# One pipeline of 32 tiles for constants, norms, projections and index products

## The chip, the cores and the metric

One core of one Trainium2 chip. The metric is the device time of one execution in microseconds, from the slowest (here the only) core. A second number is the span in the profile, from the first to the last instruction of the profiled execution.

## What is computed

A layer of attention and a layer of feed-forward, over x of 2 batches, 2048 tokens and 256 features, in float32. Attention has 16 heads of 16 and, beside them, an index of 4 heads of 64 that picks for each token the 128 tokens that it may attend to. The reference, cut:

```python
x = x + attn(layernorm(x)); x = x + ffn(layernorm(x))
# attn, with x normalised
qkv = (x @ w_qkv.T).reshape(b, s, 3, H, DK)
q, k, v = _rope(qkv[:, :, 0]), _rope(qkv[:, :, 1]), qkv[:, :, 2]
qi = (x @ w_qi.T).reshape(b, s, HI, DI)
ki, wi = x @ w_ki.T, x @ w_wi.T
dots = jnp.einsum('bthd,bsd->bths', qi, ki)
idx_scores = (jax.nn.relu(dots) * wi[:, :, :, None]).sum(axis=2)
...
_, top_idx = jax.lax.top_k(masked_scores, K)
scores = jnp.where(allow[:, None], q·k / sqrt(DK), -inf)
out = softmax(scores) · v @ w_o.T
```

## The kernel before

The program runs in five stretches with a barrier of all engines, and a clearing of semaphores by SyncE (`clear`, L425), behind each: constants (L1460 to L1491), `prepare` for batch 1, `prepare` for batch 0, `attention` for both batches (L433), `feed_forward` (L1115).

The constants: GpSimd makes the identities `identf` and `identb`, the diagonal `hide` and `sign`; VectorE fills V with ones (L1487) and a row of ones, which SyncE copies 16 times into the last three rows of K99 (L1468); woT and tables are loaded.

`prepare` (L174) takes one batch, 16 tiles of 128 tokens. VectorE takes the spreads of all 16 tiles (bn_stats L277, bn_aggr L280), ScalarE one square root (L341), VectorE one reciprocal and 16 normalisations (L282, L285). Then comes a loop over tiles i. TensorE turns tile i + 1 of x (`turn`, L376), multiplies tile i by the weights of q, k, v and wi (`project`, L386; q and k into pA, v and wi into pB) and turns the parts of tile i - 3 (`turn_parts`, L397). ScalarE copies the turned tile into xnT (L345), takes V and wi (L349, L351), and writes the first and the second of three bfloat16 parts of the rotated q and k (L355, L359). VectorE rotates q and k (`rope`, L296 to L298) and copies turned parts to `stage` (L306). GpSimd adds the two halves of the rotation (rot, L322) and subtracts the parts (rem, L330; lo, L335). Every engine takes its instructions in the written order and waits by semaphores; `split` has three slots. Behind the loop come 12 index products (qi twice and ki once, for each group of four tiles, L419), which ScalarE takes (L367). SyncE stores parts by groups (L252), qi by groups (L261), and for batch 1 all of V and kiT (L258, L263); with batch 0 it loads the keys of the first two groups behind the stores of the groups 1 and 2 (L246).

`attention` begins with loads of qi (L584) and of Q (L568). None of its code, and none of `feed_forward`, is touched by the change.

Of the kernel before, what the change touches and what calls it, by code (L numbers as in the profile page):

```python
# [17 lines left out]
KEYS_FIRST = 2  # L18
P = 128
# [154 lines left out]
def prepare(nc, b, x, w, tabs, consts, keep, scratch):  # L174
# [3 lines left out]
    qkD, qiD, wi = qkD[b], qiD[b], wi[:, b * NT:(b + 1) * NT, :]  # L178
    now = KEYS_FIRST if b == 0 else 0
    identf, identb = consts  # L180
    with ExitStack() as ctx:
        sb = lambda n, s, d: ctx.enter_context(nc.sbuf_tensor(f"{n}_{b}", s, d))
        ps = lambda n, s, d: ctx.enter_context(nc.psum_tensor(f"{n}_{b}", s, d))
        sems = []

        def sem(n):
            sems.append(ctx.enter_context(nc.semaphore(f"{n}_{b}")))
            return sems[-1]

        xn = sb("xn", [P, NT, D], FP32)  # L190
        stats = sb("stats", [P, NT, 6], FP32)
        mv = sb("mv", [P, NT, 2], FP32)
        sd = sb("sd", [P, NT], FP32)
        rstd = sb("rstd", [P, NT], FP32)
        eps = sb("eps", [P, 1], FP32)
        xnT = sb("xnT", [P, KD, S], FP32)
# [13 lines left out]
        pT = [ps(f"pT{k}", [P, KD, P], FP32) for k in range(2)]  # L210
# [3 lines left out]
        x_in = [sem(f"x_in{g}") for g in range(NG)]  # L214
# [7 lines left out]
        qi_out, k_in, spilled = [sem(f"qi_out{k}") for k in range(2)], sem("k_in"), sem("spilled")  # L222

        wide = lambda a, i: a[:, i % 3, :].rearrange("p (h d) -> p h d", d=DK)
        parts = lambda i: split[:, i % 3, :].rearrange("p (h s d) -> p h s d", s=PARTS, d=DK)

        with nc.Block() as block:

            @block.sync
            def _(sp):  # L230
                xb = x.rearrange("(b t p) d -> b p t d", b=B, p=P)
                for g in range(NG):
                    sp.dma_start(xn[:, g * GT:(g + 1) * GT, :], xb[b, :, g * GT:(g + 1) * GT, :]).then_inc(x_in[g], 16)
                sp.dma_start(wqkv[:, :, 0:3 * D], w["qkvT"].rearrange("(k p) n -> p k n", p=P)).then_inc(w_in, 16)
                sp.dma_start(wqkv[:, :, 3 * D:], w["wiT"].rearrange("(k p) n -> p k n", p=P)).then_inc(w_in, 16)
                for a, t in zip((cos, sin, nsin), tabs):
                    sp.dma_start(a[:], t).then_inc(tab_in, 16)
                sp.dma_start(wqi[:], w["qiT"].rearrange("(k p) n -> p k n", p=P)).then_inc(wi_in, 16)
                for c in range(2):
                    sp.dma_start(wki[:, :, c * DI:(c + 1) * DI], w["kiT"].rearrange("(k p) n -> p k n", p=P)).then_inc(wi_in, 16)  # L240

                def load_keys(g):

                    sp.wait_ge(stored[g % 2], 32 * (g // 2 + 1))
                    for r, part in enumerate(K_SLOTS):
                        sp.dma_start(K99[r * DK:(r + 1) * DK, :, g * GW:(g + 1) * GW],  # L246
                                     qkD[1].rearrange("(h s d) t -> s d h t", s=PARTS, d=DK)[part][:, :, g * GW:(g + 1) * GW]).then_inc(k_in, 16)

                for g in range(NG):
                    sp.wait_ge(staged, 2 * GT * (g + 1))  # L250
                    for c in range(2):
                        sp.dma_start(qkD[c].rearrange("(hp p) t -> p hp t", p=2 * PARTS * DK)[:, :, g * GW:(g + 1) * GW],  # L252
                                     stage[:, g % 2, c]).then_inc(stored[g % 2], 16)
                    if 1 <= g <= now:
                        load_keys(g - 1)
                if b:
                    sp.wait_ge(v_taken, 2 * NT)
                    sp.dma_start(vD, V[:]).then_inc(spilled, 16)  # L258
                for g in range(NG):
                    sp.wait_ge(index_taken, 3 * (g + 1))  # L260
                    sp.dma_start(qiD[:, :, g * GW:(g + 1) * GW], qi[:, g % 2]).then_inc(qi_out[g % 2], 16)  # L261
                if b:
                    sp.dma_start(kiD, kiT[:]).then_inc(spilled, 16)  # L263
                    sp.wait_ge(spilled, 32)
                else:
                    sp.wait_ge(k_in, 16 * len(K_SLOTS) * now)
                for k in range(2):
                    sp.wait_ge(qi_out[k], 16 * (NG // 2))
                    sp.wait_ge(stored[k], 32 * (NG // 2))

            @block.vector
            def _(dve):
                dve.memset(eps[:], EPS).then_inc(eps_set, 1)
                for i in range(NT):
                    if i % GT == 0:
                        dve.wait_ge(x_in[i // GT], 16)
                    dve.bn_stats(out=stats[:, i, :], in_=xn[:, i, :]).then_inc(stats_done, 1)  # L277
                for i in range(NT):
                    dve.wait_ge(stats_done, i + 1)
                    dve.bn_aggr(out=mv[:, i, :], in_=stats[:, i, :]).then_inc(mv_done, 1)  # L280
                dve.wait_ge(sd_done, 1)
                dve.reciprocal(rstd[:], sd[:]).then_inc(rstd_done, 1)  # L282
                dve.wait_ge(rstd_done, 1)
                for i in range(NT):
                    dve.tensor_scalar(xn[:, i, :], xn[:, i, :], mv[:, i, 0:1], rstd[:, i:i + 1], ALU.subtract, ALU.mult).then_inc(xn_done, 1)  # L285
                dve.wait_ge(tab_in, 16 * len(tabs))

                def rope(i):
# [3 lines left out]
                    bc = lambda t, n: t[:, i, :].unsqueeze(1).to_broadcast([P, 2 * H, n])  # L292
# [15 lines left out]
                for i in range(NT + 3):  # L308
                    if i < NT:
                        rope(i)  # L310
                    if i >= 3:
                        take_parts(i - 3)

            @block.gpsimd
            def _(pool):
                for i in range(NT + 2):
                    if i < NT:
# [5 lines left out]
                    if 1 <= i <= NT:  # L323
# [14 lines left out]
            def _(act):  # L338
                act.wait_ge(mv_done, NT)
                act.wait_ge(eps_set, 1)  # L340
                act.activation(sd[:], mv[:, :, 1], ACT.Sqrt, bias=eps[:, 0:1]).then_inc(sd_done, 1)  # L341
                for i in range(NT + 2):
                    if i < NT:
                        act.wait_ge(turned, i + 1)
                        act.activation(xnT[:, :, i * P:(i + 1) * P], pT[i % 2][:], ACT.Copy).then_inc(xT_done, 1)  # L345
                    if 1 <= i <= NT:
                        k = i - 1
                        act.wait_ge(qkv_done, k + 1)
                        act.activation(V[:, k, 0:H * VW].rearrange("p (h d) -> p h d", d=VW)[:, :, 0:DK],  # L349
                                       pB[k % 2][:, 0:D].rearrange("p (h d) -> p h d", d=DK), ACT.Copy).then_inc(v_taken, 1)  # L350
                        act.activation(wi[:, k, :], pB[k % 2][:, D:D + HI], ACT.Copy).then_inc(v_taken, 1)  # L351
                        act.wait_ge(rot_done, k + 1)
                        if k >= 3:
                            act.wait_ge(split_turned, 2 * (k - 2))
                        act.activation(parts(k)[:, :, 0, :], wide(rot, k), ACT.Copy).then_inc(hi_done, 1)  # L355
                    if i >= 2:
# [3 lines left out]
                banks = pA + pB  # L360
                for n in range(3 * NG):
                    g, m = n // 3, n % 3
                    act.wait_ge(index_done, n + 1)
                    if m == 0 and g >= 2:
                        act.wait_ge(qi_out[g % 2], 16 * (g // 2))
                    dst = kiT[:, g * GW:(g + 1) * GW] if m == 2 else qi[:, g % 2, m, :]
                    act.activation(dst, banks[n % 4][:], ACT.Copy).then_inc(index_taken, 1)  # L367

            @block.tensor
            def _(pe):  # L370
                def turn(i):
                    pe.wait_ge(xn_done, i + 1)
                    if i >= 2:
                        pe.wait_ge(xT_done, i - 1)
                    for k in range(KD):
                        mm = pe.transpose(pT[i % 2][:, k, :], xn[:, i, k * P:(k + 1) * P], identf[:])  # L376
                    mm.then_inc(turned, 1)

                def project(i):
# [4 lines left out]
                    for dst, c0, c1 in ((pA, 0, 2 * D), (pB, 2 * D, 3 * D + HI)):  # L384
                        for k in range(KD):
                            mm = pe.matmul(dst[i % 2][:, 0:c1 - c0], xnT[:, k, i * P:(i + 1) * P], wqkv[:, k, c0:c1],  # L386
# [3 lines left out]
                def turn_parts(i):  # L390
                    pe.wait_ge(lo_done, i + 1)
                    for c in range(2):
                        if i >= 1:
                            pe.wait_ge(staged, 2 * (i - 1) + c + 1)
                        for hp in range(H // 2):
                            c0 = (c * (H // 2) + hp) * 2 * PARTS * DK
                            mm = pe.transpose(pS[c][0:2 * PARTS * DK, hp, :], split[:, i % 3, c0:c0 + 2 * PARTS * DK], identb[:])  # L397
                        mm.then_inc(split_turned, 1)

                turn(0)  # L400
                pe.wait_ge(w_in, 32)
                for i in range(NT + 3):
                    if i + 1 < NT:
                        turn(i + 1)
                    if i < NT:
                        project(i)
                    if i >= 3:
                        turn_parts(i - 3)
                pe.wait_ge(wi_in, 48)
                pe.wait_ge(t_done, 3 * NT)  # L410
                pe.wait_ge(v_taken, 2 * NT)
                banks = pA + pB
                for n in range(3 * NG):
                    g, m = n // 3, n % 3
                    if n >= 4:
                        pe.wait_ge(index_taken, n - 3)
                    for k in range(KD):
                        lhs = wki[:, k, :] if m == 2 else wqi[:, k, m * P:(m + 1) * P]
# [1110 lines left out]
```

## Time and profile before

| what | value |
|---|---|
| time of the runs shown | 2384.3 us median of 3 (2376.99 to 2386.39) |
| the profiled execution | 2382.54 us, span 2380.8 us, mean granted clock 0.888 |
| busy share: TensorE, VectorE, ScalarE, GpSimd | 78%, 58%, 65%, 25% |
| DMA queue of SyncE | 80048 packets, 78.48 MB, 17.5% of 16 engines |

The shares are means over five stretches that differ. A term for a stretch has to be read from that stretch, between its first and last instruction.

### The profile page before, as it was taken

How to read it: one execution, taken by the hardware profiler on the slowest of the kernel's cores; microseconds unless marked ns; L12 is line 12 of the kernel's file. 1: busy time of each engine (PE TensorE's matmuls, PEld its weight loads, DVE VectorE, ACT ScalarE, POOL GpSimd, SP SyncE). 2: the span in 40 equal slices, each digit the busy share in tenths (PEclk: the TensorE clock that was granted, in tenths of full speed). 3: DMA queues.
4: the chain of work that ended last, by engine and by line, in shares of the span. 5: the costliest groups of instructions: out<-in, count | busy, mean ns of one | idle time of the engine just before them, and what ended most of it. 6: DMA issues, size and time to landing. Idle time of an engine off the chain costs nothing. (4 is left out here: it accounts for less than half of the span.)

```text
span 2380.8 us, 28219 instructions
## 1 busy us (share of the span) xinstructions
PE 1867.4 (78%) x9164; PEld 701.4 (29%) x9164; DVE 1388.6 (58%) x3173; ACT 1543.5 (65%) x2874; POOL 590.4 (25%) x738
## 2 busy tenths in 40 slices
PE   3858547778888887887886777788888789986997
PEld 2525212222222222332222223222322233333333
DVE  4525166886788787832232796788687760006345
ACT  1324388886777788556885886778688736654442
POOL 2718133433333430010210443344232000000000
PEclk9979756888988999998998888999899999998998
DMA  2255832011001100032225103000300000002002
GB/s 69 83 176 113 135 41 41 3 23 30 3 3 22 27 15 9 1 48 36 29 30 85 34 3 39 12 5 1 48 1 1 1 19 1 1 9 81 0 0 71
DMA packets 80197, 80.30 MB, mean 34 GB/s; under 512 B 8704, under 2 KB 76544, under 8 KB 79664
## 3 DMA queue, kind: packets, MB, share of 16 engines
q1 hardware_dynamic: 80048, 78.48, 17.5%
q8 instruction: 73, 1.20, 0.2%
q14 instruction: 76, 0.62, 0.1%
HBM read 49.31 MB, written 28.57 MB: 33 GB/s over the span
## 5 line engine op out<-in xcount | busy, mean ns | idle before, releaser
L710 DVE CUSTOM_DVE_ANT_0 work<-ring,work 128x1024 bf16<-128x1024 f32 (+7 forms) x768 | 670.7, 909 | 278.3 <-PE ring L1054 275.2
L852 ACT ACTIVATE prob<-ring 128x1024 f32<-128x1024 f32 (+3 forms) x640 | 555.3, 889 | 368.3 <-PE ring L983 367.2
L982 PE MATMUL ring<-Q,K 99*128 99x512 bf16 (+3 forms) x1280 | 471.5, 376 | 84.5 <-ACT prob L852 41.7
L1054 PE MATMUL ring<-K,Q 96*128 96x512 bf16 (+3 forms) x1264 | 364.9, 379 | 150.4 <-DVE mx L710 45.8
L983 PE MATMUL ring<-maskT,hide 128*128 128x512 fp8e4 (+3 forms) x1280 | 468.4, 374 | 0.0
L819 POOL TENSOR_TENSOR sc<-sc,relu 128x512 f32<-128x512 f32 (+3 forms) x234 | 262.4, 1122 | 590.6 <-DVE relu L699 358.7
L998 PE MATMUL pO<-prob,V 128*32 128x512 f32 (+3 forms) x2560 | 317.3, 570 | 21.7 <-ACT prob L852 21.4
L927 ACT ACTIVATE unread<-sc,small 128x256 fp8e4<-128x256 f32 (+14 forms) x240 | 301.2, 1255 | 7.8
L982 PEld LDWEIGHTS ring<-Q,K 99*128 99x128 bf16 x1280 | 131.6, 103 | 354.9 <-ACT prob L852 136.0
L1054 PEld LDWEIGHTS ring<-K,Q 96*128 96x128 bf16 x1264 | 91.9, 100 | 489.1 <-DVE mx L710 179.3
L972 PE MATMUL ring<-kiT,qi_t 64*128 64x512 f32 (+3 forms) x624 | 177.1, 648 | 35.6 <-DMA qi_t<-qi_scratch 11.1
L699 DVE TENSOR_SCALAR relu<-ring,wi 128x512 f32<-128x512 f32 (+3 forms) x234 | 150.9, 673 | 57.8 <-PE ring L972 57.5
L983 PEld LDWEIGHTS ring<-maskT,hide 128*128 128x128 bf16 x1280 | 133.2, 104 | 103.9 <-issue 26.1
L902 ACT ACTIVATE small<-small 128x1 f32<-128x1 f32 x270 | 104.3, 386 | 47.0 <-POOL small L804 39.0
L798 POOL TENSOR_SCALAR small<-small 128x2 f32<-128x2 f32 x30 | 7.3, 244 | 494.6 <-ACT unread L925 494.6
L733 DVE RECIPROCAL rsum<-pX 128x16 f32<-128x16 f32 x32 | 8.2, 258 | 183.1 <-PE pX L1020 182.0
L998 PEld LDWEIGHTS pO<-prob,V 128*32 128x32 f32 x2560 | 52.0, 111 | 147.2 <-issue 96.6
L825 POOL TENSOR_TENSOR sc<-sc,tables 128x512 f32<-128x512 f32 (+3 forms) x78 | 87.5, 1122 | 6.1
L1400 PE MATMUL pW<-hT,w 128*128 128x512 f32 x192 | 88.3, 602 | 0.5 <-ACT h L1327 0.5
L699 DVE TENSOR_SCALAR sc<-ring,wi 128x512 f32<-128x512 f32 (+3 forms) x78 | 52.8, 677 | 60.0 <-PE ring L972 59.4
L903 ACT ACTIVATE small<-small 128x1 f32<-128x1 f32 x270 | 79.4, 294 | 8.7
L972 PEld LDWEIGHTS ring<-kiT,qi_t 64*128 64x128 f32 x624 | 52.4, 204 | 106.3 <-issue 45.5
(165 smaller groups left out, 2167.1 us busy)
## 6 DMA issues: line engine op xcount, KB each, us to landing
qk_parts<-stage SPq DMA_DIRECT2D x16, 768.0 KB, 7.5
K<-qk_parts SPq DMA_DIRECT2D x48, 256.0 KB, 11.1
Q<-qk_parts SPq DMA_DIRECT2D x48, 256.0 KB, 10.6
xn<-x_dram SPq DMA_DIRECT2D x8, 512.0 KB, 5.5
qi_scratch<-qi SPq DMA_DIRECT2D x8, 512.0 KB, 3.0
xg<-x_dram SPq DMA_DIRECT2D x8, 512.0 KB, 4.2
x_scratch<-xg SPq DMA_DIRECT2D x8, 512.0 KB, 3.1
x<-x_scratch SPq DMA_DIRECT2D x8, 512.0 KB, 6.0
```

The source lines that it names most:

```text
L699: dve.tensor_scalar(relu[:, n % 4, 0:w] if h else sc[:, u % 2, k0:k0 + w], ring[slot][:, a, 0:w], 0.0, wi[:, u, h:h + 1], ALU.max, ALU.mul ...
L710: dve.tensor_tensor_reduce(out=junk[:, c % 2, 0:w], in0=view(key, w), in1=bias[:, k * PW:k * PW + w], scale=1.0, scalar=-3.0e38, op0=ALU.a ...
L819: pool.tensor_tensor(part, part, relu[:, a % 4, 0:w], ALU.add).then_inc(summed, 1)
L852: act.activation(prob[:, (2 * n + p) % 4, :, c0:GW], ring[slot][:, :, c0:GW], ACT.Exp, scale=float(DK) ** -0.5).then_inc(taken["exp"], 1)
L902: link(act.activation(at[:], v[:], ACT.Identity, bias=curve[:, 1:2], scale=curve[:, 0:1]))
L927: ins = act.activation(above[:, 0:n] if k == COUNTS - 1 else off, scores, ACT.Sign, bias=minus_t[:, 0:1], accum_out=f[:, u % 2:u % 2 + 1], ...
L972: mm = pe.matmul(r[:, a, 0:w], qi[rows, u % 2, hp, :], kiT[rows, k0:k0 + w], start=True, stop=True)
L982: pe.matmul(r[:, a, c0:GW], keys(g, h, j * P, P), Q99[g % 2][:, h, c0:GW], start=True, stop=False)
L983: mm = pe.matmul(r[:, a, c0:GW], hide[:], maskT[g % 2][:, j, c0:GW], start=False, stop=True)
L998: mm = pe.matmul(pO[32 * q:32 * q + 32, c0:GW], V[:, j, h * VW:h * VW + 32], prob[:, (2 * n + q // 2) % 4, q % 2, c0:GW], start=(j == 0), ...
L1054: mm = pe.matmul(r[:, c // 512, 0:cw], Q99[g % 2][0:KR, h, t * P:(t + 1) * P], (first_keys[:, h, :] if u == NT else keys(g, h, k * PW + c, ...
L1400: mm = pe.matmul(pW[q][:], w1[:, k, q * P:(q + 1) * P], hT[:, k, cols], start=(k == 0), stop=(k == KD - 1))
```

## The change

`prepare` is called once, for both batches, and holds the constants too. Its loop has 32 tiles: batch 1 first, then batch 0.

- Norms go by groups of four tiles. `spreads(g)` and `normalise(g)` of the first two groups stand ahead of the loop, those of group g = i // 4 + 2 in it, behind tile i with i % 4 = 0 and 2; ScalarE's square root stands behind tile i % 4 = 1. `stats`, `mv`, `sd` and `rstd` hold two groups.
- An index product of group g stands behind the turn in each of the tiles 4g + 4, 4g + 5 and 4g + 6, and ScalarE takes it at the end of its tile. It uses the two banks `pT` in turns with the turned x; `xnT` holds two groups.
- Parts are turned four tiles late (`LAG`), and `split` has four slots.
- Fills of the constants and of V are GpSimd's; the row of ones lies in `qi`, and the first copy into `qi` waits until the 16 loads of it are through.
- SyncE loads the first x, then the weights, and the rest behind; x of batch 0 by groups as tiles of batch 1 are turned; V and kiT of batch 1 are stored by groups, and later copies into them wait for the stores.

```diff
-def prepare(nc, b, x, w, tabs, consts, keep, scratch):
+def prepare(nc, x, w, tabs, ranks, consts, keep, scratch):
...
+    batch = lambda i: B - 1 - i // NT
...
-        split = sb("split", [P, 3, 2 * H * PARTS * DK], BF16)
+        split = sb("split", [P, LAG, 2 * H * PARTS * DK], BF16)
...
+        def index_at(i):
+
+            g, m = divmod(i - GT, GT)
+            return (g, m) if 0 <= g < NGB and m < 3 else None
...
                 for g in range(NGB):
+                    b, k = batch(g * GT), g % NG
+                    if g < NG:
+                        sp.wait_ge(turned, GT * (g + 1))
+                        load_x(g + NG)
+                        sp.wait_ge(v_taken, 2 * GT * (g + 1))
+                        sp.dma_start(vD[:, k * GT:(k + 1) * GT, :], V[:, k * GT:(k + 1) * GT, :]).then_inc(v_out[k], 16)
+                    sp.wait_ge(index_taken, 3 * (g + 1))
+                    sp.dma_start(qiD[b][:, :, k * GW:(k + 1) * GW], qi[:, g % 2]).then_inc(qi_out[g % 2], 16)
...
+                    if 0 <= g - NG - 1 < KEYS_FIRST:
+                        load_keys(g - NG - 1)
...
-                for i in range(NT + 3):
-                    if i < NT:
+                spreads(0)
+                normalise(0)
+                spreads(1)
+                normalise(1)
+                dve.wait_ge(tab_in, 16 * len(tabs))
+                for i in range(NTB + LAG):
+                    if i < NTB:
                         rope(i)
-                    if i >= 3:
-                        take_parts(i - 3)
+                    if i >= LAG:
+                        take_parts(i - LAG)
+                    g = i // GT + 2
+                    if g < NGB and i % GT == 0:
+                        spreads(g)
+                    if g < NGB and i % GT == 2:
+                        normalise(g)
...
+                pool.memset(V[:], 1.0).then_inc(const_done, 1)
...
+                deviations(0)
+                deviations(1)
+                act.wait_ge(const_done, 5)
+                for i in range(NTB + GT):
...
+                    if index_at(i):
+                        take_index(i)
+                    if i % GT == 1 and i // GT + 2 < NGB:
+                        deviations(i // GT + 2)
...
+                def bank(key):
+
+                    n = use[key]
+                    if n >= 2:
+                        before = uses[n - 2]
+                        if before[0] == "turn":
+                            pe.wait_ge(xT_done, before[1] + 1)
+                        else:
+                            pe.wait_ge(index_taken, 3 * before[1] + before[2] + 1)
+                    return pT[n % 2]
...
-                for i in range(NT + 3):
-                    if i + 1 < NT:
+                for i in range(NTB + LAG):
+                    if i + 1 < NTB:
                         turn(i + 1)
-                    if i < NT:
+                    if index_at(i):
+                        if i == GT:
+                            pe.wait_ge(wi_in, 48)
+                        index(i)
+                    if i < NTB:
                         project(i)
-                    if i >= 3:
-                        turn_parts(i - 3)
+                    if i >= LAG:
+                        turn_parts(i - LAG)
```

TensorE, the end of the loop over batch 1 before (pT holds the turned x, pA and pB the projections, pS the turned parts):

```order
L376 MATMUL pT_1<-identf,xn 128x128 x2
L386 MATMUL pA_1<-wqkv,xnT 128x512 x2
L386 MATMUL pB_1<-wqkv,xnT 128x260 x2
L397 MATMUL pS_1<-identb,split 96x128 x16
L386 MATMUL pA_1<-wqkv,xnT 128x512 x2
L386 MATMUL pB_1<-wqkv,xnT 128x260 x2
L397 MATMUL pS_1<-identb,split 96x128 x64
L419 MATMUL pA_1<-xnT,wqi 128x512 x4
L419 MATMUL pB_1<-xnT,wki 128x512 x2
```

and in the loop now, three tiles of four:

```order
L470 MATMUL pT<-identf,xn 128x128 x2
L479 MATMUL pT<-xnT,wqi 128x512 x2
L489 MATMUL pA<-wqkv,xnT 128x512 x2
L489 MATMUL pB<-wqkv,xnT 128x260 x2
L500 MATMUL pS<-identb,split 96x128 x16
L470 MATMUL pT<-identf,xn 128x128 x2
L479 MATMUL pT<-xnT,wki 128x512 x2
L489 MATMUL pA<-wqkv,xnT 128x512 x2
L489 MATMUL pB<-wqkv,xnT 128x260 x2
L500 MATMUL pS<-identb,split 96x128 x16
L470 MATMUL pT<-identf,xn 128x128 x2
L489 MATMUL pA<-wqkv,xnT 128x512 x2
```

The products have moved from behind the loop to a place between a turn and a projection, into the banks of the turned x.

VectorE, the start of a `prepare` before:

```order
L273 MEMSET eps 128x1
L277 BN_STATS stats<-xn 128x6 x16
L280 BN_AGGR mv<-stats 128x2 x16
L282 RECIPROCAL rstd<-sd 128x16
L285 TENSOR_SCALAR xn<-xn,mv,rstd 128x256 x16
L296 TENSOR_TENSOR t_1<-pA_1,cos 128x512
```

and now, in the loop, the tiles i % 4 = 0, 1 and 2:

```order
L344 COPY stage<-pS 96x8x128 x2
L311 BN_STATS stats<-xn 128x6 x4
L314 BN_AGGR mv<-stats 128x2 x4
L334 TENSOR_TENSOR t<-pA,cos 128x512
L335 TENSOR_TENSOR t<-pA,nsin 128x256
L336 TENSOR_TENSOR t<-pA,sin 128x256
L344 COPY stage<-pS 96x8x128 x2
L334 TENSOR_TENSOR t<-pA,cos 128x512
L335 TENSOR_TENSOR t<-pA,nsin 128x256
L336 TENSOR_TENSOR t<-pA,sin 128x256
L344 COPY stage<-pS 96x8x128 x2
L320 RECIPROCAL rstd<-sd 128x4
```

Spreads and normalisations by four now stand between the rotations and the copies of parts.

SyncE's queue, the end of the second `prepare` before:

```order
L252 DMA qk_parts<-stage 96x8x512 x2
L246 DMA K<-qk_parts 16x16x512 x6
L252 DMA qk_parts<-stage 96x8x512 x2
L261 DMA qi_scratch<-qi 256x1x512 x4
L227 UNCONDITIONAL_BRANCH
L429 ISA x33
```

and now (the last row of each is the clearing of semaphores):

```order
L290 DMA qk_parts<-stage 96x8x512 x2
L274 DMA K<-qk_parts 16x16x512 x6
L285 DMA qi_scratch<-qi 256x1x512
L290 DMA qk_parts<-stage 96x8x512 x2
L243 UNCONDITIONAL_BRANCH
L525 ISA x49
```

One store of qi is left there, ahead of the last stores of parts, and there are more semaphores to clear.

## Rows read from the trace of the kernel before

**Rows 1.** Busy time in two stretches: us, engines (instructions), clock, DMA share, GB/s.

```profile
0.00:270.60 270.60, 179.51 (x928) 106.36 (x928) 113.49 (x262) 77.68 (x187) 113.39 (x108) 0.91 0.43 115
270.60:2380.80 2110.20, 1687.88 (x8236) 594.99 (x8236) 1275.15 (x2911) 1465.87 (x2687) 477.01 (x630) 0.88 0.15 23
```

**Rows 2.** Timeline of SyncE's queue: start, length, engine, line, what, count.

```profile
0.72 0.45 SPq L1464 DMA_DIRECT2D woT<-oT_dram  x1
...
7.79 11.15 SPq L1468 DMA_DIRECT2D K<-ones  x16
21.59 2.04 SPq L233 DMA_DIRECT2D xn<-x_dram  x4
...
270.62 0.59 SPq L584 DMA_DIRECT2D qi_t<-qi_scratch  x1
```

**Rows 3.** Timeline of all engines, two tiles in the first loop.

```profile
87.19 1.09 PE L397 MATMUL pS<-identb,split 128*96 128x128 bf16 x16 [1.17 <-POOL split L335]
...
88.07 0.20 PEld L376 LDWEIGHTS pT<-identf,xn 128*128 128x128 f32 x2
...
90.07 1.04 PE L386 MATMUL pB<-wqkv,xnT 128*128 128x260 f32 x4
...
91.92 0.20 PEld L376 LDWEIGHTS pT<-identf,xn 128*128 128x128 f32 x2
...
92.42 1.27 DVE L306 COPY stage<-pS 96x1024 bf16<-96x1024 bf16 x2
92.58 1.26 POOL L322 TENSOR_TENSOR rot<-t 128x512 f32<-128x512 f32 x1 [1.59 <-DVE t L298]
...
95.53 0.37 ACT L345 ACTIVATE xnT<-pT 128x256 f32<-128x256 f32 x1
...
96.13 1.09 PE L397 MATMUL pS<-identb,split 128*96 128x128 bf16 x16 [1.17 <-POOL split L335]
```

**Rows 4.** Busy time in a stretch of the loop and in the second drain.

```profile
75.00:90.00 15.00, 12.67 (x81) 7.86 (x80) 8.65 (x17) 6.43 (x17) 12.69 (x12) 1.00 0.30 83
...
226.00:244.00 18.00, 12.34 (x92) 9.26 (x92) 9.04 (x16) 4.08 (x10) 10.63 (x10) 0.72 1.08 173
```

**Rows 5.** Timeline, index products behind the first loop.

```profile
122.00 1.88 PE L419 MATMUL pB<-xnT,wqi 128*128 128x512 f32 x4
...
122.20 0.60 ACT L367 ACTIVATE kiT<-pB 128x512 f32<-128x512 f32 x1 [1.12 <-PE pB L419]
...
123.72 1.88 PE L419 MATMUL pA<-xnT,wqi 128*128 128x512 f32 x4
```

**Rows 6.** Timeline, norms and first four projections of batch 1.

```profile
25.62 5.90 DVE L277 BATCH_NORM_STATS2 stats<-xn 128x6 f32<-128x256 f32 x16 [3.89 <-DMA xn<-x_dram]
...
31.44 1.15 DVE L280 BATCH_NORM_AGGREGATE mv<-stats 128x2 f32<-128x6 f32 x16
...
33.25 5.26 DVE L285 TENSOR_SCALAR xn<-xn,mv,rstd 128x256 f32<-128x256 f32 x16
...
34.88 3.78 PE L386 MATMUL pA<-wqkv,xnT 128*128 128x512 f32 x4
...
38.45 1.34 PE L386 MATMUL pB<-wqkv,xnT 128*128 128x260 f32 x4
...
49.26 1.04 PE L386 MATMUL pB<-wqkv,xnT 128*128 128x260 f32 x4
```

**Rows 7.** Attention's line 720 on VectorE (min/median/max ns), and timelines at 318 us.

```profile
L720 DVE TENSOR_SCALAR mrem<-mx x16: 174/175/1205, 298.7 to 1438.4; 128x16 f32<-128x16 f32 x16
...
318.24 1.21 DVE L720 TENSOR_SCALAR mrem<-mx 128x16 f32<-128x16 f32 x1
...
318.15 1.26 POOL L825 TENSOR_TENSOR sc<-sc,tables 128x512 f32<-128x512 f32 x1
```

**Rows 8.** SyncE's queue, and DMA rate from 240 to 270 us in slices of 0.75.

```profile
229.04 0.88 SPq L252 DMA_DIRECT2D qk_parts<-stage  x2
...
GB/s 107 124 128 107 126 128 102 130 127 108 161 206 276 380 388 389 388 343 270 123 139 382 183 0 0 0 0 188 388 123 0 0 0 0 235 390 74 0 0 0
```

More of the change, by code:

```diff
@@ L18 @@
 KEYS_FIRST = 2
+LAG = 4
 P = 128
@@ L221, in prepare @@
         stored = [sem(f"stored{k}") for k in range(2)]
-        qi_out, k_in, spilled = [sem(f"qi_out{k}") for k in range(2)], sem("k_in"), sem("spilled")
+        qi_out = [sem(f"qi_out{k}") for k in range(2)]
+        k_in = sem("k_in")
+        v_out, ki_out = [sem(f"v_out{g}") for g in range(NG)], [sem(f"ki_out{g}") for g in range(NG)]
         wide = lambda a, i: a[:, i % 3, :].rearrange("p (h d) -> p h d", d=DK)
-        parts = lambda i: split[:, i % 3, :].rearrange("p (h s d) -> p h s d", s=PARTS, d=DK)
+        parts = lambda i: split[:, i % LAG, :].rearrange("p (h s d) -> p h s d", s=PARTS, d=DK)
+        column = lambda i: slice(i % (2 * GT) * P, (i % (2 * GT) + 1) * P)
+        def index_at(i):
+            g, m = divmod(i - GT, GT)
+            return (g, m) if 0 <= g < NGB and m < 3 else None
+        use, uses = {("turn", 0): 0}, [("turn", 0)]
+        for i in range(NTB + GT):
+            for key in [("turn", i + 1)] * (i + 1 < NTB) + [("index",) + (index_at(i) or ())] * (index_at(i) is not None):
+                use[key] = len(uses)
+                uses.append(key)
         with nc.Block() as block:
@@ L273, in _, with spreads, normalise @@
                 dve.memset(eps[:], EPS).then_inc(eps_set, 1)
[L274 to L286, printed above, removed]
+                dve.memset(ones, 1.0).then_inc(ones_set, 1)
+                def spreads(g):
+                    dve.wait_ge(x_in[g], 16)
+                    if g >= 2:
+                        dve.wait_ge(xn_done, GT * (g - 1))
+                    for i in range(g * GT, (g + 1) * GT):
+                        dve.bn_stats(out=stats[:, i % (2 * GT), :], in_=xn[:, i % NT, :]).then_inc(stats_done, 1)
+                    for i in range(g * GT, (g + 1) * GT):
+                        dve.wait_ge(stats_done, i + 1)
+                        dve.bn_aggr(out=mv[:, i % (2 * GT), :], in_=stats[:, i % (2 * GT), :]).then_inc(mv_done, 1)
+                def normalise(g):
+                    c = slice(g % 2 * GT, (g % 2 + 1) * GT)
+                    dve.wait_ge(sd_done, g + 1)
+                    dve.reciprocal(rstd[:, c], sd[:, c]).then_inc(rstd_done, 1)
+                    dve.wait_ge(rstd_done, g + 1)
+                    for i in range(g * GT, (g + 1) * GT):
+                        k = i % (2 * GT)
+                        dve.tensor_scalar(xn[:, i % NT, :], xn[:, i % NT, :], mv[:, k, 0:1], rstd[:, k:k + 1], ALU.subtract, ALU.mult).then_inc(xn_done, 1)
                 def rope(i):
@@ new lines, in take_index @@
+                def take_index(i):
+                    g, m = index_at(i)
+                    n, k = 3 * g + m, g % NG
+                    act.wait_ge(index_done, n + 1)
+                    if m == 0:
+                        if g < 2:
+                            act.wait_ge(ones_out, 16 * H)
+                        else:
+                            act.wait_ge(qi_out[g % 2], 16 * (g // 2))
+                    if m == 2 and g >= NG:
+                        act.wait_ge(ki_out[k], 16)
+                    dst = kiT[:, k * GW:(k + 1) * GW] if m == 2 else qi[:, g % 2, m, :]
+                    act.activation(dst, pT[use["index", g, m] % 2][:], ACT.Copy).then_inc(index_taken, 1)
@@ L344, in _ @@
+                deviations(0)
+                deviations(1)
+                act.wait_ge(const_done, 5)
+                for i in range(NTB + GT):
+                    if i < NTB:
                         act.wait_ge(turned, i + 1)
-                        act.activation(xnT[:, :, i * P:(i + 1) * P], pT[i % 2][:], ACT.Copy).then_inc(xT_done, 1)
-                    if 1 <= i <= NT:
+                        if i >= 2 * GT and i % GT == 0:
+                            act.wait_ge(index_done, 3 * (i // GT - 1))
+                        act.activation(xnT[:, :, column(i)], pT[use["turn", i] % 2][:, 0:D].rearrange("p (k q) -> p k q", q=P), ACT.Copy).then_inc(xT_done, 1)
+                    if 1 <= i <= NTB:
```

183 lines of the change are left out of this document (77 added, 106 removed).

## Prediction

> **What bounds the kernel now.** I read the windows by stage first. Attention's first instruction comes at 270.6 us, and attention and feed-forward take the other 2110.2 us [rows 1]. Their code is the same word for word, they stand behind a barrier at which all engines meet, and they find the same data in the same places. So each microsecond by which that first instruction moves is a microsecond of the span, and only the first 270.6 us are to be worked out.
>
> SyncE's queue, in order of time, shows their stretches: constants until 21.59, when the first rows of x are asked for, then two preparations, one behind the other [rows 2].
>
> The instructions of one stretch of the loop show what closes it. Call P the moment at which a tile's projection is done; here P = 90.07 + 1.04 = 91.11. VectorE rotates, GpSimd starts at P + 1.47 its three instructions in a row (rot, rem, lo), ScalarE is through to the next copy of xT at 95.90, P + 4.79. TensorE's own work from one turn of x to the next is 91.92 - 88.07 = 3.85 us, yet two tiles take 96.13 - 87.19 = 8.94, since every second tile it waits 1.17 for GpSimd's lo before it may turn parts [rows 3]. The clock stays at 2.4 GHz in spite of that wait (1.00); in the drain, where waits are longer, its mean is 0.72, a mixture of that level and 1.2 GHz [rows 4]. The index products come only after the loop, each 123.72 - 122.00 = 1.72 us on TensorE [rows 5].
>
> **The change, part by part.** I follow the moment at which attention may start.
>
> *Start.* The first load is issued near 0.72 instead of 21.59 and lands 4.03 us later, as 25.62 - 21.59 [rows 2, 6]: 4.75. Four tiles' spreads are a quarter of 5.90 and of 1.15, 1.8 us; square root and reciprocal take what lies between 32.59 and 33.25, 0.7; four normalisations are a quarter of 5.26, 1.3 [rows 6]. The first group is done at 8.5. ScalarE copies the first xT only behind the second group's square root, 2.2 later (10.7), and the copy takes 0.4 [rows 3]: 11.1. The second group must have landed by 8.5; if it waits as long again as the first did, that is up to 4 us more, otherwise nothing. The first projection runs at 1.2 GHz as before, 38.45 + 1.34 - 34.88 = 4.91 [rows 6], so the first P moves from 39.79 to 16.0. The next three took until 50.30, 10.5 us [rows 6]; spreads of the third group now stand between two rotations, 0.5. **Fourth projection done: 27.0.**
>
> *Hidden at the start.* V's fill moves to GpSimd. At the rate of rot, 1.26 us for 512 columns [rows 3], 4592 columns take 11.3 us; ScalarE needs them at 10.7, so 0 to 3 us, and I take 0, since a fill reads nothing. The sixteen loads of ones go behind the weights on SyncE, at 0.70 each [rows 2]: with eleven issues ahead they end near 20, and the first copy of a product, which now waits for them, comes after 30. The second batch's x is asked for some 20 us before it is needed. The stores of V and kiT, once at the end, go out under the loop, where the DMA engines are 0.30 busy [rows 4]; without that cover they would stand in the tail.
>
> *Loop.* With parts turned four tiles late, lo has one more tile's time, and the 1.17 goes. TensorE is next: 28 tiles at 3.85, 107.8 us, and 21 of the 24 products at 1.72, 36.1 (the last three fall in the drain). Is ScalarE in time? It now takes a product, 0.60 [rows 5], ahead of each xT: P + 4.79 + 0.60 = P + 5.4. TensorE asks for that xT at P + 0.81 + 3.85 + 1.72 = P + 6.4 where the tile between has a product, and at P + 4.66 where it has none (then nothing was taken, and xT comes at P + 4.79). So no stall of note: **170.9**.
>
> *A new wait in the loop.* Spreads and normalisations of six groups now run beside GpSimd, which was idle in both stretches of norms before. What that does is shown in attention: a VectorE instruction of 128x16, 0.17 us in the median, took 1.21 at 318.24, until GpSimd's instruction of 318.15 ended at 319.41 [rows 7]. Normalisations are such instructions, from SBUF into SBUF. They begin when rotation and copies end, P + 2.6 (93.69 - 91.11) [rows 3], while GpSimd is busy from P + 1.5 to P + 5.0. Unhindered they end at P + 4.3; if each finds GpSimd at work, the first waits out rem, the second lo, and then GpSimd has nothing before the next rotation: P + 6.5. The next rotation is due at P + 3.85, so it is 0.4 to 2.7 late; of that 1.0 fits into the gap between 5.4 and 6.4 above. Stall 0 to 1.6 for each of six groups, 0 to 10 us; I take 7, nearer the end that [rows 7] shows. **Last projection done: T = 178.**
>
> A rule says more of this. The Trainium skill, SBUF — State Buffer, "Who interferes with whom", has VectorE and GpSimd share a pair of ports as an exclusive lock, the loser standing still for the whole instruction, and counts tensor_scalar among those that can take it, but not a VectorE instruction with one SBUF input outside the two-port modes. By that rule bn_stats would wait for nothing, and the sum would be the one above. No row of this kernel has bn_stats beside GpSimd. By rows alone its price is 0 or a wait of up to two GpSimd instructions for each group, of which the gap takes all but 0.5: 0 to 3 us, and I take 0.
>
> *Drain and end.* The last group's stores but one, the keys of one group (six loads) and the last group's stores are issued in this order in both kernels. Before, from the issue at 229.04, the DMA engines were never idle until the last store had passed at some 253.9 (nineteenth slice of 0.75 us from 240): 24.9 us [rows 8]. Now the first of these is issued at T + 2.7, and the last 512 KB of qi go ahead of the last store, 1.4 us at 385 GB/s [rows 8]; TensorE's and VectorE's drain is shorter than that. All has landed at T + 29.0 = 207. Before, the last transfer passed at 267.8 and attention began at 270.62, 2.9 us with 33 semaphores to clear; now 49: 2.9 to 4.3, I take 3.7. **Attention starts at 210.6, 60.0 us earlier.**
>
> The profiled execution took 2382.5 us for a span of 2380.8; 2382.5 - 60.0 = 2322.5. The median shown is 1.8 above that execution; I say **2323 us**.
>
> **Rivals.**
> - *The parts fit better.* Normalisations slip through in a row, or the last stores pass beside the keys (keys are slow at some 120 GB/s, stores run at 385 [rows 8]): 7 less, or 6 less, or both: 2310 to 2317. For it: most of the 16 instructions in [rows 7] did not wait. Against: GpSimd was mostly idle beside those.
> - *The loop still closes in two tiles.* ScalarE takes everything in order, and its new copy lies ahead of each xT; if the chain over rot, hi and mid is a little longer than in [rows 3], two tiles take 8.94 and their products again, 8.94/2 + 0.75 x 1.72 = 5.76 a tile instead of 5.14: 28 x 0.62 = 17 more, 2340. The margin against it is the 1.0 above.
> - *Each product holds TensorE.* The change would not do what it says: products share two banks with the turns of x, and if each waits for a copy that is not done (0.4 to 0.6 us and its way), 21 x 1.0 = 21 more: 2344.
> - *Slower: TensorE at 1.2 GHz.* If the new stalls let the clock fall in the loop, as in the drain [rows 4], a group of four tiles, 4 x 3.85 + 3 x 1.72 = 20.6 us, takes up to twice that: 7 x 20.6 = 144 more, 2467. It turns the sign from three of the seven groups on (60.0/20.6 = 2.9). Against: with a wait of 1.17 in each 8.94 the clock was 1.00, and TensorE is to wait less.
>
> **How the numbers follow.** Forecast 0.52, better fit 0.20, two-tile loop 0.18, held products 0.06, clock 0.04. The likeliest gives 2323. Below, better fit on both counts (2310) and half the distance by which the lowest of the three runs lies under their median (7) give 2306; above, the two-tile loop with the second group's late landing gives 2342. Outside lie the clock and part of the held products. Half a percent, 12 us, is about what can be told from no change; of the cases all but the clock are beyond it, and I leave 0.02 for a start and tail that give the gain back: faster 0.95, same 0.02, slower 0.03.
>
> **What would show it.** In the profile after: the first projection near 11 us at half clock; a mean of 20.6 us for four tiles with three products and a granted clock of 1.00 from 40 to 170; lo done well ahead of each turn of parts; normalisations longer than 0.41 us where rem or lo runs; first attention load near 211. A loop over 22.5 us for a group of four would make the ScalarE chain, not TensorE, the bound; a first projection past 16 or a last landing past T + 33 would move the sum by as much; a granted clock near 0.5 in the loop would make the forecast wrong altogether.

## The result and the profile after

The changed kernel took 2318.66 us, median of four runs (2306.53 to 2332.89), beside 2385.35 for the kernel before (four runs, 2376.99 to 2388.04): ratio 0.9728, 95% interval 0.9668 to 0.9789, faster. The forecast was 2323 with a range of 2306 to 2342. The profiled execution is the quickest of the four, 2306.53 us with a span of 2304.8.

| what | value after |
|---|---|
| time of the runs | 2318.66 us median of 4 (2306.53 to 2332.89) |
| the profiled execution | 2306.53 us, span 2304.8 us, mean granted clock 0.897 |
| attention's first load issued | 206.62 us (before 270.62) |

Two stretches, split at that load, answer to [rows 1], and below them stand the loop and one group of four tiles in it (columns as there):

```profile
0.00:206.62 206.62, 166.90 (x928) 102.61 (x928) 119.00 (x266) 76.42 (x193) 117.81 (x109) 0.95 0.55 144
206.62:2304.80 2098.18, 1675.96 (x8236) 592.54 (x8236) 1274.71 (x2911) 1466.61 (x2687) 477.97 (x630) 0.89 0.14 23
20.00:180.00 160.00, 153.07 (x853) 94.17 (x854) 103.87 (x221) 71.52 (x183) 107.94 (x93) 1.00 0.49 132
...
75.00:96.26 21.26, 20.45 (x118) 12.67 (x117) 14.88 (x33) 9.35 (x25) 14.04 (x13) 1.00 0.54 164
```

Ahead of attention 64.0 us are gone (forecast: 60.0). The rest, whose code is the same, took 2098.2 us instead of 2110.2; that difference of 12.0 is not the change's (the control below). In the loop TensorE is busy in 153 of 160 us at a granted clock of 1.00.

The start, from the timeline of all engines (answers to [rows 6]):

```profile
4.71 1.41 DVE L311 BATCH_NORM_STATS2 stats<-xn 128x6 f32<-128x256 f32 x4 [1.71 <-DMA xn<-x_dram]
...
6.47 1.28 ACT L406 ACT_TABLE_LOAD   x1 [6.47 <-DVE mv L314]
...
7.77 0.30 ACT L406 ACTIVATE sd<-mv,eps 128x4 f32<-128x4 f32 x1
...
8.31 1.38 DVE L324 TENSOR_SCALAR xn<-xn,mv,rstd 128x256 f32<-128x256 f32 x4
...
11.32 0.30 ACT L406 ACTIVATE sd<-mv,eps 128x4 f32<-128x4 f32 x1 [3.25 <-DVE mv L314]
11.52 0.64 ACT L431 ACTIVATE xnT<-pT 128x256 f32<-128x256 f32 x2
...
15.51 1.31 PE L489 MATMUL pB<-wqkv,xnT 128*128 128x260 f32 x4
```

x lands at 4.71 (forecast 4.75). Then ScalarE loads a table for its first square root while VectorE waits, 1.28 us that I had not counted. The first projection is done at 15.51 + 1.31 = 16.82 (forecast 16.0).

One tile of the loop in which norms stand, and the start of the next two (answers to [rows 3]):

```profile
68.59 1.04 PE L489 MATMUL pB<-wqkv,xnT 128*128 128x260 f32 x4
68.62 1.15 POOL L390 TENSOR_TENSOR rem<-rot,split 128x512 f32<-128x512 f32 x1
68.62 3.11 DVE L324 TENSOR_SCALAR xn<-xn,mv,rstd 128x256 f32<-128x256 f32 x4
...
69.74 1.20 POOL L395 TENSOR_TENSOR split<-rem,split 128x512 bf16<-128x512 f32 x1
...
71.65 0.68 DVE L334 TENSOR_TENSOR t<-pA,cos 128x512 f32<-128x512 f32 x1
...
76.03 0.58 ACT L421 ACTIVATE qi<-pT 128x512 f32<-128x512 f32 x1
76.51 0.38 ACT L431 ACTIVATE xnT<-pT 128x256 f32<-128x256 f32 x1
...
77.03 0.41 PE L470 MATMUL pT<-identf,xn 128*128 128x128 f32 x2 [0.79 <-ACT xnT L431]
```

The chain is to be read downward. The projection of tile 3 of a group is done at 68.59 + 1.04 = 69.63, and its rotation is due then. But four normalisations, which began together with GpSimd's rem, take 3.11 us instead of the 1.38 of the start, where GpSimd did nothing; the rotation starts at 71.65, 2.0 late. By way of rot and the first two parts (hi and mid) ScalarE is late too. It copies a product and then xT, the turned x, and TensorE stands still for 0.79 us at 77.03, as the next turn needs the bank of that xT. From 20 to 177 us this is its only wait that comes again in each of the six groups with norms (us in total, times, longest):

```profile
PE pT L470 <- ACT xnT L431: 4.4, 6, 0.8
```

The durations of the two kinds of norm instructions (min/median/max ns) say which of them waits:

```profile
L311 DVE BATCH_NORM_STATS2 stats<-xn x32: 403/408/428, 4.7 to 121.4; 128x6 f32<-128x256 f32 x32
...
L324 DVE TENSOR_SCALAR xn<-xn,mv,rstd x32: 400/407/1374, 8.3 to 135.1; 128x256 f32<-128x256 f32 x32
```

bn_stats, 24 of whose 32 stand in the loop beside GpSimd's work, never waits; normalisations do, up to 0.97 us. Last, SyncE's queue at the end (answers to [rows 2, 8]), and the DMA rate from 175 to 210 us in slices of 0.875:

```profile
177.39 2.52 SPq L290 DMA_DIRECT2D qk_parts<-stage  x2
179.95 5.21 SPq L274 DMA_DIRECT2D K<-qk_parts  x6
185.20 0.52 SPq L285 DMA_DIRECT2D qi_scratch<-qi  x1
187.05 3.50 SPq L290 DMA_DIRECT2D qk_parts<-stage  x2
206.62 0.59 SPq L680 DMA_DIRECT2D qi_t<-qi_scratch  x1
```

```profile
GB/s 149 221 186 222 296 286 328 289 312 261 178 190 136 140 114 136 122 123 136 111 144 115 150 194 300 366 387 387 352 296 142 14 0 0 0 0 0 60 207 190
```

From the last store but one to attention pass 29.2 us: some 25.2 until the last transfer has passed (the rate falls to zero in the 33rd slice) and some 4 to the first load, in which barrier and clearing lie.

With three rows of the kernel before that were not needed for the forecast (last projection of batch 1, first and last of batch 0; timeline of TensorE) the 64.0 us can be split:

```profile
102.68 1.04 PE L386 MATMUL pB<-wqkv,xnT 128*128 128x260 f32 x4
...
164.90 1.26 PE L386 MATMUL pB<-wqkv,xnT 128*128 128x260 f32 x4
...
229.09 1.04 PE L386 MATMUL pB<-wqkv,xnT 128*128 128x260 f32 x4
```

| piece of the path | before | after | difference | forecast |
|---|---|---|---|---|
| to the end of the first projection | 39.79 | 16.82 | -23.0 | -23.8 |
| from there to the end of the last | 190.34 | 157.96 | -32.4 | -28.3 |
| from there to attention's first load (the drain) | 40.49 | 31.84 | -8.7 | -7.8 |

The middle row before is two loops of 15 tiles at 63.9 and 64.0 and, between them, 62.4 from the last projection of batch 1 to the first of batch 0: its tail, products, stores, barrier, loads and norms. After, the last projection ends at T = 174.78 (forecast 178).

### The profile page after: what moved, and what is told of

Read it like the earlier page. It is cut to its first block and busy times, and to the rows that moved or that the text cites. A ratio compares the mean times of both kernels' runs of the same rounds, so it can differ in the third digit from the quotient of the medians.

```text
span 2304.8 us, 28202 instructions
## 1 busy us (share of the span) xinstructions
PE 1842.9 (80%) x9164; PEld 695.2 (30%) x9164; DVE 1393.7 (60%) x3177; ACT 1543.0 (67%) x2880; POOL 595.8 (26%) x739
## 5 line engine op out<-in xcount | busy, mean ns | idle before, releaser
L1078 PE MATMUL ring<-Q,K 99*128 99x512 bf16 (+3 forms) x1280 | 465.5, 372 | 84.8 <-ACT prob L948 42.8
L1079 PE MATMUL ring<-maskT,hide 128*128 128x512 fp8e4 (+3 forms) x1280 | 462.3, 369 | 0.0
```

The source lines that it names most:

```text
L1078: pe.matmul(r[:, a, c0:GW], keys(g, h, j * P, P), Q99[g % 2][:, h, c0:GW], start=True, stop=False)
L1079: mm = pe.matmul(r[:, a, c0:GW], hide[:], maskT[g % 2][:, j, c0:GW], start=False, stop=True)
```

## The experiments

My theory: the gain lies ahead of attention alone; TensorE closes the loop but for one wait a group that comes from the normalisations; the drain is DMA time. Since runs of one kernel differ by up to 26 us, most edits are read by the moment of attention's first load and by the step from one group's store to the next, not by totals. One run each, unless said otherwise.

**The control.** The changed kernel again, five rounds.

> The changed kernel again, as a control. Theory: what lies ahead of attention repeats to within 0.3 us (first load at 206.3 to 206.9), and the runs differ by what attention takes, 1861 to 1881 us from its first load to feed-forward's in the nine profiles so far with no order by edit: median 2312 to 2326. Rival, the shorter attention of the profiled run (1861) belongs to the change: attention again within 3 us of 1861 and every run near 2306.

Measured: 2318.21 us, median of six (2311.65 to 2324.82), ratio 0.9727 (0.9693 to 0.9761). The last projection ended at 175.26, attention's first load went out at 208.32: the expectation of 206.3 to 206.9 was too narrow, a drain differs by 1.2 us from one run to the next, and shifts of attention under 2 us mean nothing. The start varies as well: the first projection is done at 16.58 to 17.40 in the seven profiles that share it (control 17.32). From there to the first load of feed-forward it took 1873.3 us, the first profiled run 1861.0. Windows of 230 us at the same place in attention, 250 us behind its first load, of the first profiled run and then of the control:

```profile
456.60:686.60 230.00, 181.58 (x914) 62.62 (x915) 182.06 (x423) 175.60 (x319) 85.16 (x102) 0.91 0.09 15
```

```profile
458.30:688.30 230.00, 183.74 (x883) 61.70 (x887) 177.94 (x408) 172.44 (x314) 85.04 (x102) 0.88 0.09 15
```

The same code got 914 matmuls done at a clock of 0.91 and 883 at 0.88. Over all eleven profiles attention, the same in all but for the key loads of two, took 1861.0 to 1881.1 us without an order by edit (kernel before 1874.1). Behind attention's first load the control took 2109.2 us in all, 1.0 less than the kernel before. So the 12.0 us of the first pair of profiles are that spread, and the rival that they belong to the change falls.

**Products twice.**

```diff
-                    for k in range(KD):
+                    for k in list(range(KD)) * 2:
                         lhs = wki[:, k, :] if m == 2 else wqi[:, k, m * P:(m + 1) * P]
```

> Each index product is computed twice into the same bank. Theory, TensorE closes the loop: 21 products in the loop at 1.72 us more, 36.1, less the six waits of 0.79 that the longer tiles cover, so attention's first load 31 to 36 us later, 238 to 243; the three in the drain lie under its DMA. Rival, ScalarE or GpSimd closes the loop and the products fill its gaps: less than 20 us later, under 227. Rival, the bank of each product is waited for: over 36 us.

Measured: attention at 238.35, 31.7 later. Stores of parts by group, SyncE's queue:

```profile
83.46 0.90 SPq L290 DMA_DIRECT2D qk_parts<-stage  x2
108.89 0.90 SPq L290 DMA_DIRECT2D qk_parts<-stage  x2
```

A group takes 25.43 us instead of 21.26, and TensorE no longer waits for ScalarE in the loop: 25.43 less three products of 1.72 is 20.27. TensorE closes the loop, and its own work is 20.3 us a group.

**Copies twice.** ScalarE copies each product a second time, behind a semaphore of the first copy.

```diff
...
+                    act.activation(dst, pT[use["index", g, m] % 2][:], ACT.Copy).then_inc(first_copy, 1)
+                    act.wait_ge(first_copy, n + 1)
                     act.activation(dst, pT[use["index", g, m] % 2][:], ACT.Copy).then_inc(index_taken, 1)
```

> ScalarE copies each index product twice, the second behind the end of the first: some 0.65 us more in 21 tiles. Theory, ScalarE has room except in the one tile of a group that already waits for xT: 0 to 0.65 us for each of seven groups, attention's first load 0 to 4.6 us later, 206.6 to 211.2. Rival, the chain over ScalarE closes the loop: 21 x 0.65 = 13.7 later, 220.

Measured: attention at 210.73, 4.1 later. TensorE's waits:

```profile
PE pT L472 <- ACT xnT L433: 8.2, 6, 1.4
```

Still six waits, each 0.6 longer; a group takes 21.88 us. Three copies more on ScalarE cost one of them. In the other tiles ScalarE has room for one copy more, 0.6 us of the 1.0 that the forecast gave it.

**Norms behind tile 3.**

```diff
-                    if g < NGB and i % GT == 2:
+                    if g < NGB and i % GT == 3:
                         normalise(g)
```

> The four normalisations of a group stand behind tile i % 4 = 3 instead of 2, ahead of a tile with a product. Theory: the normalisations wait for GpSimd (3.11 us for four instead of 1.6), the rotation behind them starts 2.0 us late, and ScalarE's next xT makes TensorE wait 0.79 once in each of six groups; ahead of a tile with a product the rotation is due 1.7 us later, so that wait goes: attention's first load 4 to 5 us earlier, 201.6 to 202.6, with the normalisations as long as before. Rival, the wait is ScalarE's own (the copy of a product ahead of xT): 206.6. Rival, the rotation of tile 0, now behind both, is late as well: 206.6 to 211.

Measured: attention at 201.32, 5.3 earlier, a little more than expected. Stores by group, then the durations of the normalisations:

```profile
70.34 0.90 SPq L290 DMA_DIRECT2D qk_parts<-stage  x2
90.62 0.90 SPq L290 DMA_DIRECT2D qk_parts<-stage  x2
```

```profile
L324 DVE TENSOR_SCALAR xn<-xn,mv,rstd x32: 399/406/1371, 8.3 to 134.0; 128x256 f32<-128x256 f32 x32
```

The normalisations wait as before (3.11 us for four in the steady loop), but the group takes 20.28 us, which is TensorE's work alone: ahead of a tile with a product the late rotation is still in time. So the stall was theirs, 0.98 us a group, and not ScalarE's order. The last projection ends at 168.95, 5.8 earlier.

**A lag of three.**

```diff
-LAG = 4
+LAG = 3
```

> Parts turned three tiles late, split with three slots, else the changed kernel. Read as the moment of attention's first load (206.62 us with a lag of four). Theory: lo of tile i - 3 comes 5.0 us behind the projection of tile i - 1, so with a lag of three TensorE waits 1.2 us only in the one tile of four that has no product ahead of it (3.85 us from one projection to the next); part of that lies over the 0.79 us that it waits for xT in the next tile anyway. Seven groups, 0.4 to 1.2 each: attention 3 to 9 us later, 209.5 to 215.5. Rival, the old two-tile loop with its products on top: 17 us later, 223 or more. Rival, the lag does nothing here: 206.6.

Measured: the last projection ends at 179.73, 5.0 later, and attention starts at 208.18, only 1.6 later, which the control's own spread would hide. TensorE's waits:

```profile
PE pS L500 <- POOL split L395: 11.6, 9, 1.5
```

The wait for lo is back, 1.3 each, but it takes the place of the wait for xT, so a group takes 21.76, just 0.50 more. The 28 tiles of the loop take 4.3 us more, and the first projection was 0.6 late in this run. SyncE's last store but one and attention's first load:

```profile
178.79 0.89 SPq L290 DMA_DIRECT2D qk_parts<-stage  x2
...
208.18 0.59 SPq L680 DMA_DIRECT2D qi_t<-qi_scratch  x1
```

With one tile's parts less to turn behind the loop, that store goes out 0.9 us ahead of the end of the last projection instead of 2.6 behind it, and the drain is 3.4 us shorter. The expectation of 3 to 9 us was too high since I priced the loop and forgot the drain.

**The lag alone, in the kernel before.** Slots and waits follow the lag; qi lies in xn for room.

```diff
-        split = sb("split", [P, 3, 2 * H * PARTS * DK], BF16)
+        split = sb("split", [P, 4, 2 * H * PARTS * DK], BF16)
...
-                    if i >= 3:
-                        turn_parts(i - 3)
+                    if i >= 4:
+                        turn_parts(i - 4)
```

> The kernel before with one part of the change alone: parts turned four tiles late, split with four slots (room is made by letting qi lie in xn, which is free behind the loop). Theory: without products a tile falls from 4.47 us (8.94 for two, with one wait of 1.17 for lo) to what ScalarE's chain or TensorE allow, 3.85 to 4.0, so 0.47 to 0.62 for each of 13 tiles of steady loop in each of two loops, less one tile's turn of parts more in each drain (0.9): the batch 0 loop and the batch 1 loop end 5 to 7 us earlier each, attention's first load 270.6 - 10 to 14 = 257 to 261. Rival, ScalarE's chain alone sets the two-tile period: 270 to 271. Rival, drains give the loop's gain back as in the run with a lag of three (3.9 won in the loop, 2.4 lost in the drain): 263 to 268.

Measured: attention at 257.22, 13.4 earlier. TensorE, turns of x in the loop:

```profile
82.15 0.39 PE L376 MATMUL pT<-identf,xn 128*128 128x128 f32 x2
...
86.01 0.39 PE L376 MATMUL pT<-identf,xn 128*128 128x128 f32 x2
...
89.85 0.39 PE L376 MATMUL pT<-identf,xn 128*128 128x128 f32 x2
```

A tile takes 3.85 us, TensorE's own work in [rows 3], instead of 4.47. So the lag is worth much where nothing else fills the time until lo is there, and little where products do. (The kernel before was profiled once; 13.4 is far above what start and drain vary by.) The total, 2374.8 beside 2373.8 for the kernel before in the same call, shows none of it: attention's spread hides 13 us in one run.

**Keys of group 1 by attention.**

```diff
-KEYS_FIRST = 2
+KEYS_FIRST = 1
...
-                    if u in (1, 4):
-                        load_keys(0, KEYS_FIRST + u // 4)
+                    if u in (0, 1, 4):
+                        load_keys(0, KEYS_FIRST + (0, 1, 4).index(u))
```

> The keys of group 1 (1.5 MB in six loads) leave the drain of the preparation; attention loads them behind its first Q. Theory: the drain is DMA time (29.2 to 29.9 us from the issue of the last store but one to attention in five runs, whenever the last store was issued), and the keys are 12 to 13 of it; without them the last store, 8 to 10 us behind T + 2.6, is the bound: attention's first load 8 to 11 us earlier, 196 to 199, and the end as much earlier, as group 1 is wanted only four tiles into attention. Rival, the keys only move: attention's first instructions wait for Q behind a fuller queue and the end is within 3 us of the changed kernel's (compare first feed-forward instruction minus attention's first load). Rival, the drain is bound by the last turns and stores: 204 or later.

Measured: attention at 198.71, 7.9 earlier. SyncE's queue:

```profile
177.25 2.27 SPq L290 DMA_DIRECT2D qk_parts<-stage  x2
...
186.91 0.89 SPq L290 DMA_DIRECT2D qk_parts<-stage  x2
198.71 0.60 SPq L680 DMA_DIRECT2D qi_t<-qi_scratch  x1
...
214.70 11.85 SPq L672 DMA_DIRECT2D K<-qk_parts  x6
```

From the last store but one pass 21.5 us, where the runs that load these keys in the drain have 29.2 to 30.5, whether the last store follows 10 or 15 us behind it. So the drain was DMA time. The DMA rate from 175 to 205 us in slices of 0.75 shows what bounds it now:

```profile
GB/s 197 182 203 164 272 255 288 324 292 340 247 122 179 385 175 0 3 274 209 273 341 289 330 231 113 33 0 11 0 0 0 0 0 119 260 135 111 150 123 105
```

In the 16th and 17th slice, when the last store is issued (186.91), next to nothing passes (0 and 3): DMA now waits for the last turns and for this store. Attention's first 107.7 us and its 1875.2 in all are within those of the other profiles: nothing is paid back that can be seen, though a few microseconds in the total would not show.

**Table and first copy early.** A square root of eps as ScalarE's first instruction, and the second group's behind the first xT.

```diff
...
                 act.wait_ge(eps_set, 1)
+                act.activation(warm[:], eps[:], ACT.Sqrt)
...
                 deviations(0)
-                deviations(1)
                 act.wait_ge(const_done, 5)
...
+                    if i == 0:
+                        deviations(1)
```

> At the start a square root of eps on ScalarE comes first, so that the table is loaded while x is, and the second group's square root stands behind the first copy of xT instead of ahead of it. Theory: the table's 1.28 us and the wait of 11.52 - 9.4 for the second group lie on the path to the first projection (16.82 us): it is done at 13.3 to 13.8, all else moves with it, attention's first load 3.0 to 3.5 us earlier, 203.1 to 203.6. Rival, the weights land only then, and the first projection waits for them: 205 to 206.6. Rival, a later stretch (second group's normalisation, loads) absorbs it: T within 0.5 of 174.8.

Measured: attention at 203.79, 2.8 earlier, the last projection at 171.28, 3.5 earlier; the drain took 0.7 more. Timeline of the start:

```profile
0.72 1.28 ACT L400 ACT_TABLE_LOAD   x1 [0.72 <-PEq L1572]
...
6.37 0.30 ACT L407 ACTIVATE sd<-mv,eps 128x4 f32<-128x4 f32 x1 [4.16 <-DVE mv L314]
...
8.23 0.38 ACT L431 ACTIVATE xnT<-pT 128x256 f32<-128x256 f32 x1 [1.57 <-PE pT L472]
...
12.25 1.13 PE L491 MATMUL pB<-wqkv,xnT 128*128 128x260 f32 x4
```

The table is loaded while x is, and the first projection is done at 13.38 instead of 16.82. The weights were there in time. The two edits were not run apart; the first square root comes 1.4 earlier (6.37 instead of 7.77), and the rest of the 3.4 lies behind it, where the copy's place was changed.

**All three together.** Five rounds, with the control.

> The three edits together: normalisations behind tile 3, keys of group 1 loaded by attention, table load and first copy of xT early. Theory: they act at three places of one path and add up: last projection done at 174.8 - 5.8 - 3.5 = 165.5, attention's first load 24.1 to 25 us behind it, 189.6 to 190.6, 16 to 17 us ahead of the changed kernel; the median as much lower, 2296 to 2310, 0.6 to 0.8% under the control. Rival, without DMA to hide it another wait takes the place (last turns and stores, or the first Q): 193 or later, or the attention longer than in every profile so far.

Measured: last projection at 166.46 (0.9 later than expected; 0.7 of it at the start, where the first projection is done at 14.10), attention at 190.51, 16.1 us ahead of the first profile of the change; 2302.62 us, median of six (2291.11 to 2304.28), ratio to the kernel before 0.9656 (0.9623 to 0.9689) where the control has 0.9727 (0.9693 to 0.9761). The medians differ by 15.6 us, 0.7%. Its slowest run is faster than the control's fastest. This version beats both kernels, and attention starts earlier by the sum of what its parts showed: 5.3 + 7.9 + 2.8 = 16.0.

## Why the prediction was right, and where its steps were off

*What counts.* That a microsecond by which attention starts earlier is a microsecond of the time held: 64.0 by the first pair of profiles, 62.3 by the control's, and 66.7 and 66.3 between the medians. It holds for medians, and there within the few microseconds that attention's spread of 20 us leaves, not for one run.

*Start.* The landing (4.71), the size of the norms, the second group in time and the first projection at half clock were as worked out. The step that failed is "square root and reciprocal take what lies between 32.59 and 33.25, 0.7": that row was read from a kernel in which the table had been loaded while x was on its way, ahead of the spreads at 25.62:

```profile
21.81 1.28 ACT L341 ACT_TABLE_LOAD   x1 [21.81 <-DVE eps L273]
```

The rows of after show 1.28 us in front of the square root. The Trainium skill, ScalarE: Activation LUTs, "What ACT_TABLE_LOAD costs", gives some 1283 ns for the load itself, the same for every set, and the trace agrees (1.28). In the profile of after, the first projection came 0.8 late, the fourth, at 27.42, 0.4.

*V's fill* was priced at 11.3 us by GpSimd's additions; the row of after shows 3.93 (2.34 to 6.27). Nothing hung on it.

*Loop.* TensorE is the bound, as forecast: a product more costs it 1.72. Its work for the 28 tiles was put at 144; with norms behind tile 3 they took 141.8. The stall was taken as 7 us; it was 0.98 in five groups and 0.7 in the first, 5.6 in all. Its mechanism was right in its parts: normalisations that begin when rotation and copies end, two GpSimd instructions waited out (3.11 - 1.38 = 1.7 us for four), a rotation 2.0 late (forecast 0.4 to 2.7), and a part of it taken up by room on ScalarE. ScalarE's order costs nothing beside that: the doubled copies added 0.6 a group, so the two-tile rival had no place, and the waits for the banks of the turns are those of late xT alone. The clock stayed at 1.00.

*The lag of four* is the step that was overrated. I wrote that with it "the 1.17 goes", as if the loop hung on it. The wait does go, but with products in the loop three tiles of four give lo the time anyway; a lag of three costs 0.5 to 0.6 in the six groups with norms and 1.2 in the last, 4.3 in the loop, and its shorter drain gives 3.4 back. Beside norms behind tile 3 it may be worth more, as no other wait is there to take its place; that was not run.

*bn_stats beside GpSimd* was taken as 0, and all 32 instructions lie between 403 and 428 ns. The Trainium skill, SBUF — State Buffer, "Who interferes with whom", counts tensor_scalar among those that can contend with GpSimd for the shared ports and leaves out an instruction with one SBUF input outside the two-port modes; the trace agrees on both (normalisations 400 to 1374 ns, bn_stats 403 to 428).

*Drain.* Forecast T + 32.7, measured T + 31.8: the store 2.6 behind T (2.7), transfers 25.2 (26.3), clearing some 4 (3.7). That the keys fill it is shown by taking them out.

*Sum.* By the profile 2382.5 - 64.0 = 2318.5, and the medians are 2318.7 and 2318.2. That they agree so closely is in part luck, as the runs of one kernel lie 13 to 26 us apart. The forecast was 4 us above that, of which the loop's terms make 3.6, the drain's 0.9, and the start's 0.4 go the other way. The difference lies within the range and on the side of the rival in which the parts fit better, though neither of its reasons came true: normalisations did not slip through, and the stores waited behind the keys. The upper bound of 2342 holds only half of the 4 us that the working allowed for a late second group (2340 + 4 = 2344); that group was in time.

## What to carry to other kernels

Read a change in one stage by the moment at which the next stage starts, as a total that varies by 1% hides 13 us that the profile shows plainly. Put a short piece of work that must wait for another engine ahead of the tile with the longest work on the engine that bounds the loop: here the same wait cost 0.98 us a group in one tile and nothing in the next. When a stage is moved to the start of a program, ask what its cover was hiding (a table load), and what the drain holds that is wanted only later (keys).

## What the runs showed of the hardware

- Attention took 1861.0 to 1881.1 us in eleven profiles; two of one kernel differ by 12.3, with granted clocks of 0.91 and 0.88 in the same stretch. What makes the grant differ is open; no run here tells.
- GpSimd filled 4592 columns of float32 in 3.93 us, some 1170 a microsecond, while it adds 512 in 1.26 (rot), some 410 a microsecond.
- In the drain the rate is 111 to 150 GB/s while the key loads pass and up to 387 with the stores; taking 1.5 MB of keys out of it brought attention forward by 7.9 us.
